# Expert stage of a macaron block: one TensorE signal per step, and a pipeline two steps deeper

## What was changed

TensorE's four semaphores of a step become one, `stepped`, raised by the last instruction of a step; ScalarE waits on it for all four kinds of result, and the helpers `multiplied`, `a_turned` and `summed` say at which count each is there. Within a step s TensorE now multiplies the up weights of s first, then turns the rows of s + 2 (before: s + 1), the activations of s - 2 (before: s - 1), and makes the down product of s - 4 (before: s - 2). Turned rows and activations get four buffers where they had two, in space that other stages use. ScalarE and VectorE take the activations' high and low halves first in a step. GpSimd scatters the result of s - 5 behind the gather of s + 4, where it scattered that of s - 2. The gate is written into `second`, since `slot_gate` has only four steps; the expert numbers of the down product are kept in four more registers. The matmuls and their operands' sizes are as before.

```diff
+def multiplied(s):
+    return s + 4
+def a_turned(s):
+    return s + (7 if isinstance(s, int) and s == NP - 1 else 6)
+def summed(s):
+    late = s - NP + 4 if isinstance(s, int) else -1
+    return s + 8 if late < 0 else NP + (5, 7, 8, 9)[late]
...
-        act_v = area(3592, 2, 2, I)
+        act_v = [area(at, 2, I) for at in (3592, 4104)]
+        act_v += [raw_c[:, at:at + 2 * I].rearrange("p (u i) -> p u i", u=2) for at in (0, 2 * I)]
+        xTs = [[t[:, b] for b in range(2)] + [w[:, b, :].rearrange("p (u c t) -> p u c t", u=2, c=KC) for b in range(KC)]
+               for t, w in zip(xT, qk_w)]
...
-                self.gu, self.glu, self.act = s("gu"), s("glu"), s("act")
-                self.a_T, self.a_hi, self.a_lo = s("a_T"), s("a_hi"), s("a_lo")
-                self.y_ps, self.y_sb = s("y_ps"), s("y_sb")
+                self.stepped, self.glu, self.act = s("stepped"), s("glu"), s("act")
+                self.a_hi, self.a_lo = s("a_hi"), s("a_lo")
+                self.y_sb = s("y_sb")
...
-                    if s >= 2:
-                        scatter(s - 2)
-                for s in range(NP - 2, NP):
+                    if s >= RING + 1:
+                        scatter(s - RING - 1)
+                for s in range(NP - RING - 1, NP):
                     scatter(s)
...
                 def a_hi(s, b):
-                    act.wait_ge(l.a_T, s + 1)
-                    wait(act, l.y_ps, s - 1)
+                    act.wait_ge(l.stepped, a_turned(s))
+                    if not (isinstance(s, int) and s < 2):
+                        act.wait_ge(l.stepped, summed(s - 2))
...
-                    act.wait_ge(l.gu, s + 1)
+                    act.wait_ge(l.stepped, multiplied(s))
...
                 def y_out(s, k, rounds):
-                    act.wait_ge(l.y_ps, s + 1)
+                    act.wait_ge(l.stepped, summed(s))
...
-                                                   scale=slot_gate[:, k, u:u + 1])
+                                                   scale=second[:, bass.ds(s * 2 + u, 1)])
                         if late or u == 1:
                             ins.then_inc(l.y_sb, 1)
                 def step(s, d, it):
-                    b = (1 + d) % 2
-                    if not (isinstance(s, int) and s + 1 >= NP):
-                        x_hi(s + 1, 1 - b)
+                    b, static = (1 + d) % 2, isinstance(s, int)
+                    if not (static and s < 2):
+                        a_hi(s - 2, b)
+                    x_hi(s + 2, (d + 3) % 4)
                     pair_glu(s, b)
-                    a_hi(s - 1, 1 - b)
-                    if not (isinstance(s, int) and s < 2):
-                        y_out(s - 2, (d + 3) % RING, it - (d == 0))
-                x_hi_tile(0, 0)
-                x_hi_tile(0, 1)
+                    if not (static and s < 4):
+                        y_out(s - 4, (d + 1) % RING, it - (d < 3))
+                x_hi_tile(0)
+                x_hi_tile(1)
                 x_hi(1, 1)
                 pair_glu(0, 0)
+                x_hi(2, 2)
...
+                def keep_names(k):
+                    for kept, r in zip(down_names[k % 2], names[k]):
+                        pe.reg_mov(kept, r)
...
+                def up(s, k, u, e):
+                    b = k % 2
                     if isinstance(s, int) and s == 0:
                         pe.wait_ge(l.x_lo, u + 1)
                     elif u == 0:
                         pe.wait_ge(l.x_lo, turned(s))
+                        wait(pe, l.act, s - 1)
...
-                    if u == halves(s) - 1:
-                        ins.then_inc(l.gu, 1)
...
                 def step(s, d, it):
-                    b, last = (1 + d) % 2, isinstance(s, int) and s + 1 >= NP
-                    if not last:
-                        x_transpose(s + 1, 1 - b, (d + 2) % RING, it + (d + 2) // RING)
-                    e = named((d + 1) % RING)
-                    up(s, b, 0, e[0])
-                    if not last:
-                        load_names(s + 1, (d + 2) % RING)
-                    if halves(s) == 2:
-                        up(s, b, 1, e[1])
-                    a_transpose(s - 1, 1 - b)
-                    if not (isinstance(s, int) and s < 2):
-                        down(s - 2, b, named((d + 3) % RING))
+                    k, b, static = (d + 1) % 4, (d + 1) % 2, isinstance(s, int)
+                    e = named(names[k])
+                    up(s, k, 0, e[0])
+                    if not (static and s < 3):
+                        keep_names((d + 2) % RING)
+                    load_names(s + 1, (d + 2) % RING)
+                    up(s, k, 1, e[1])
+                    ins = x_transpose(s + 2, b, (d + 3) % RING, it + (d + 3) // RING)
+                    if not (static and s < 2):
+                        ins = a_transpose(s - 2, (d + 3) % 4)
+                    if static and s == 4:
+                        pe.wait_ge(bias_split, 1)
+                        pe.wait_ge(dn_lo, E)
+                    if not (static and s < 4):
+                        ins = down(s - 4, b, named(down_names[b]))
+                    ins.then_inc(l.stepped, 1)
                 load_names(0, 0)
                 load_names(1, 1)
                 x_transpose_tile(0)
                 keep_running(6)
                 x_transpose_tile(1)
-                e = named(0)
+                e = named(names[0])
                 up(0, 0, 0, e[0])
-                x_transpose(1, 1, 1, 0)
+                x_transpose(1, 1, 1, 0).then_inc(l.stepped, 1)
                 up(0, 0, 1, e[1])
-                pe.wait_ge(bias_split, 1)
-                pe.wait_ge(dn_lo, E)
+                x_transpose(2, 0, 2, 0).then_inc(l.stepped, 1)
...
-                    down(s, s % 2, named(s % RING))
-                x_transpose(NP - 1, 1, (NP - 1) % RING, (NP - 1) // RING)
-                e = named((NP - 2) % RING)
-                up(NP - 2, 0, 0, e[0])
+                    down(s, s % 2, named(names[s % RING])).then_inc(l.stepped, 1)
+                e = named(names[(NP - 2) % RING])
+                up(NP - 2, 2, 0, e[0])
+                keep_names((NP - 5) % RING)
                 load_names(NP - 1, (NP - 1) % RING)
+                up(NP - 2, 2, 1, e[1])
+                a_transpose(NP - 4, 0)
+                down(NP - 6, 0, named(down_names[0])).then_inc(l.stepped, 1)
+                up(NP - 1, 3, 0, named(names[(NP - 1) % RING])[0])
                 a_transpose(NP - 3, 1)
+                down(NP - 5, 1, named(down_names[1])).then_inc(l.stepped, 1)
+                a_transpose(NP - 2, 2).then_inc(l.stepped, 1)
                 down_last(NP - 4)
-                up(NP - 2, 0, 1, e[1])
+                a_transpose(NP - 1, 3).then_inc(l.stepped, 1)
                 down_last(NP - 3)
-                a_transpose(NP - 2, 0)
-                up(NP - 1, 1, 0, named((NP - 1) % RING)[0])
                 down_last(NP - 2)
-                a_transpose(NP - 1, 1)
                 down_last(NP - 1)
...
                 def gates_in(s, k):
                     for u in range(halves(s)):
-                        v.scalar_tensor_tensor(out=slot_gate[:, k, u:u + 1], in0=xg[:, k, u, H:H + 1],
-                                               scalar=sign[:, bass.ds(s * 2 + u, 1)],
-                                               in1=second[:, bass.ds(s * 2 + u, 1)], op0=ALU.mult, op1=ALU.add)
-                def x_lo_tile(b, u):
+                        gate = second[:, bass.ds(s * 2 + u, 1)]
+                        v.scalar_tensor_tensor(out=gate, in0=xg[:, k, u, H:H + 1], scalar=sign[:, bass.ds(s * 2 + u, 1)],
+                                               in1=gate, op0=ALU.mult, op1=ALU.add)
...
                 def step(s, d):
-                    b = (1 + d) % 2
-                    if not (isinstance(s, int) and s + 1 >= NP):
-                        x_lo(s + 1, 1 - b, (d + 2) % RING)
-                    activate(s, b)
-                    a_lo(s - 1, 1 - b)
+                    if not (isinstance(s, int) and s < 2):
+                        a_lo(s - 2, (1 + d) % 2)
+                    x_lo(s + 2, (d + 3) % 4)
+                    activate(s, (1 + d) % 4)
```

More of the change, by code:

```diff
@@ L198, in build @@
         parity = sb("parity", [P, NS], U32)
-        slot_gate = sb("slot_gate", [P, RING, 2], F32)
         gidx = sb("gidx", [P, NS], U32)
@@ L412, in load_folded @@
                 sp.dma_start(dst[0:1, 0, :], w_bias.rearrange("(a o) -> a o", a=1)).then_inc(loaded, 16)
-            sp.wait_ge(L[0].x_T, turned(RING))
+            sp.wait_ge(L[0].stepped, turned(RING))
             for w, w_bias, c in ((Wq, bq, 0), (Wk, bk, H)):
@@ L715, in experts, with x_hi_tile, x_hi @@
             def experts(l):
-                def x_hi_tile(b, u):
-                    act.wait_ge(l.x_T, u + 1)
-                    nc.scalar.activation(xT[0][:, b, u],
+                def x_hi_tile(u):
+                    act.wait_ge(l.stepped, u + 1)
```

(116 more changed lines are left out.)

## What the kernel has to compute

```python
def ffn(x):                                   # 8 experts, 2 per token
    logits = x @ router_weight
    top_vals, top_idx = top_k(logits, 2)
    w[token, top_idx] = softmax(top_vals)
    gu = einsum('th,ehf->tef', x, gate_up_proj) + gate_up_proj_bias
    gate, up = gu[..., ::2], gu[..., 1::2]
    gate, up = minimum(gate, 7), clip(up, -7, 7)
    act = (up + 1) * gate * sigmoid(gate * 1.702)
    down = einsum('tei,eih->teh', act, down_proj) + down_proj_bias
    return einsum('te,teh->th', w, down)

x = x + 0.5 * ffn(layernorm(x))
x = x + attn(layernorm(x))                    # 16 heads, rope, no softmax
x = x + 0.5 * ffn(layernorm(x))
```

## Where the time went without the edit

| what | value |
|---|---|
| median of 3 runs | 781.3 us |
| profiled execution | 781.5 us, span 779.7 us |
| PE busy / PEld busy | 629.5 us (81%) / 525.1 us (67%) |
| DVE / ACT / POOL busy | 423.2 / 311.8 / 336.5 us |
| scatters (L558), gathers (L550) | 142 of 1020 ns mean, 142 of 994 ns mean |
| first gather, last gather of the program | 65.3 us, 715.2 us |
| first scatter, last scatter of the program | 92.7 us, 742.0 us |
| scatter, idle before it for ACT L750 | 117.0 us |
| 570 to 735 us: down high-half matmuls (L898) | 104, so 26 steps in 165 us |
| 570 to 735 us: PE waits before L889 and L893 | 10.7 us and 8.3 us |
| granted clock, 575 to 615 us / 615 to 635 us | 1.00 / 0.91 |
| gather, issue to landing, median and longest | 4.7 us, 9.9 us |

### Its profile

The page is one execution under the profiler, slowest core; times in us unless marked ns, Lnnn a source line. Parts: engine busy times, 40 slices in busy tenths (PEclk is TensorE's granted clock), DMA queues, the critical chain, the costliest instruction groups (busy, mean ns, idle before and its releaser), DMA issues.

```text
span 779.7 us, 12977 instructions
## 1 busy us (share of the span) xinstructions
PE 629.5 (81%) x3726; PEld 525.1 (67%) x3727; DVE 423.2 (54%) x1031; ACT 311.8 (40%) x626; POOL 336.5 (43%) x364
## 2 busy tenths in 40 slices
PE   3977989787988979789998993888888888988800
PEld 2744877676876867768887992767676777876700
DVE  7685643444434435477766886554444434444446
ACT  3776443333324424366653442243333434333400
POOL 7005656565655564233321000346565565665400
PEclk9999999999999989999999997799999999999955
DMA  8931322222222231445533521122222222222179
GB/s 328 362 87 55 90 94 77 63 87 72 73 86 68 67 87 43 140 144 162 161 114 104 160 91 34 35 68 76 74 68 87 67 85 69 80 80 74 49 273 373
DMA packets 51033, 85.97 MB, mean 110 GB/s; under 512 B 15636, under 2 KB 31427, under 8 KB 50486
## 3 DMA queue, kind: packets, MB, share of 16 engines
q1 hardware_dynamic: 20406, 41.71, 15.9%
q0 software_dynamic: 13664, 35.42, 14.8%
q10 hardware_dynamic: 16928, 8.41, 3.6%
HBM read 51.95 MB, written 35.39 MB: 112 GB/s over the span
## 4 chain that ended last, share of the span: by engine, by line
PE 51%; another core or an unknown queue 21%; DVE 10%; ACT 7%; issue 5%; DMA 5%; POOL 0%; ACTq 0%; DVEq 0%; SPq 0%; POOLq 0%
PE ps L900 11%; PE ps L898 10%; PE ps L899 9%; PE ps L889 7%; PE ps L1167 4%; DMA work<-y_dram 3%; PE ps L923 3%; PE ps L893 2%; ACT work L750 2%; DVE xs L1562 2%; PE ps L949 2%; DVE aT_lo L1513 2%; ACT aT_hi L733 1%; PE ps L915 1%
## 5 line engine op out<-in xcount | busy, mean ns | idle before, releaser
L558 POOL DMA_INDIRECT y_dram<-work,sidx x142 | 144.8, 1020 | 158.9 <-ACT work L750 117.0
L550 POOL DMA_INDIRECT work<-xn_dram,gidx x142 | 141.1, 994 | 47.9 <-issue 42.6
L889 PE MATMUL ps<-cst,work 128*128 128x128 f32 x688 | 108.4, 281 | 36.0 <-DVE aT_lo L1513 26.5
L898 PE MATMUL ps<-up_hi,xT_hi 128*128 x284 | 120.2, 423 | 8.9 <-issue 7.3
L889 PEld LDWEIGHTS ps<-cst,work 128*128 128x128 f32 x688 | 83.6, 144 | 58.0 <-issue 37.6
L1521 DVE TENSOR_SCALAR work<-ps 128x512 f32<-128x512 f32 x72 | 48.9, 679 | 132.2 <-ACT work L740 72.8
L900 PE MATMUL ps<-up_hi,xT_lo 128*128 x284 | 112.4, 396 | 5.9 <-issue 5.7
L899 PE MATMUL ps<-up_lo,xT_hi 128*128 x284 | 112.5, 396 | 2.3 <-issue 2.3
L740 ACT ACTIVATE work<-ps 128x512 f32<-128x512 f32 x72 | 43.1, 598 | 146.7 <-remote 85.9
L898 PE MATMUL ps<-dn_hi,aT_hi 128*128 x284 | 97.3, 343 | 0.0
L750 ACT ACTIVATE work<-ps,slot_gate 128x256 f32<-128x256 f32 x142 | 59.6, 471 | 84.8 <-PE ps L900 56.1
(11 more groups left out here) (188 smaller groups left out, 1112.9 us busy)
## 6 DMA issues: line engine op xcount, KB each, us to landing
work<-y_dram SPq DMA_DIRECT2D x32, 512.0 KB, 4.2
xs<-L_attn_x SPq DMA_DIRECT2D x4, 1024.0 KB, 6.0
up_lo<-L_ffn_gate_up_proj SPq DMA_DIRECT2D x8, 512.0 KB, 6.6
work<-q_dram SPq DMA_DIRECT2D x16, 256.0 KB, 2.7
out<-xs SPq DMA_DIRECT2D x16, 256.0 KB, 5.9
xn_dram<-work SPq DMA_DIRECT2D x16, 255.0 KB, 5.9
xn_dram<-work ACTq DMA_DIRECT2D x16, 255.0 KB, 2.2
q_dram<-work ACTq DMA_DIRECT2D x15, 256.0 KB, 2.2
```

The source lines that it names most:

```text
L550: pool.indirect_dma_start(xg[:, k, u, 1:H + 1], None, xn_dram[n], bass.IndirectOffsetOnAxis(ap=gidx[:, 2 * s + u:2 * s + u + 1], axis=0)). ...
L558: pool.indirect_dma_start(y_dram[n], bass.IndirectOffsetOnAxis(ap=sidx[:, 2 * s + u:2 * s + u + 1], axis=0), ysb[:, k, u, :], None, bounds ...
L889: ins = nc.tensor.transpose(ps[:, bank, k:k + P], src[:, u, c * P:(c + 1) * P], ident)
L898: nc.tensor.matmul(out, st_hi, mv_hi, start=start, stop=False)
```

## A guess before measuring

It took TensorE's matmul time and GpSimd's almost equal DMA rate as the bound, at 5.6 us a step; 0.8 us times 36 steps times two layers saves 58 us, about 4 us is given back: 727 us, range 706 to 752 us.

## Timing with the edit

Change in run time: +1.4%.

The changed kernel takes 790.3 us (median of 10 runs, 786.3 to 793.5) where the kernel before takes 779.3 us (10 runs); the ratio is 1.0139 with a 95% interval of 1.0102 to 1.0177, so the kernel became slightly slower, by more than the noise. It was forecast to take 727 us.

What follows compares the result with a forecast made beforehand.

Steps and rivals of the forecast that it cites:

- the waits in a step: Expert stages: 1.1 to 1.6 us of each step are waits between engines and stretches at the lower clock that come with them.
- the term of 0.8 us saved in each of 72 steps: Expert stages: each step gets 0.8 us shorter, times 36 steps times two layers, 58 us in all.
- The matmul time of a step: TensorE in the expert stages: one step's matmuls and transposes need 5.26 us at full clock.
- GpSimd's rate: GpSimd in the expert stages: four DMAs at 1.0 us plus 0.30 us between them are 5.2 us a step.
- The term "5.6 us": Step time expected after the change, as TensorE and GpSimd, so close to each other, won't be dense: 5.6 us.
- One signal per step falls into slack: ScalarE behind TensorE: the single signal's latency is hidden; four pieces need about 2.7 us and their bank is wanted only later.
- The price of the deeper start and end: Expert stages: the longer start and end of the deeper pipeline give back about 4 us.
- The forecast of how it could turn out slower: Expert steps: evictions bunch behind one signal, gathers come late, 6.35 grows to 6.9 us, ending at 820 us; slower by over 2%: 0.03.

## Review

### Why the prediction was wrong

**The main cause.** The forecast was 727 us, the median is 790.3 us against 779.3 us. The step that failed is the belief that the waits in a step (1.1 to 1.6 us of it) are latencies of the pipeline, which more depth hides; it gave the term of 0.8 us saved in each of 72 steps, 58 us. While GpSimd issues indirect DMAs one after another, TensorE's signals become visible late: in the changed kernel 24 of 68 steps by 1.3 to 5.1 us. GpSimd works off eight DMAs in 10.4 to 10.7 us, the signal that falls in the last third appears about when they end, ScalarE then works through four pieces, of which the last evicts the result, and GpSimd, which has waited 2.7 us for it, starts the next eight. That is 13.4 us for two steps with the new order and depth; it was 13.7 us before. With the rows fetched by SyncE instead (consecutive rows, so that the output is that of other rows), GpSimd issues pairs with gaps, no signal is late, the changed kernel took 704.5 us, and a step takes 5.2 us. With scatters to scratch in the freed places it took 804.1 us and 27 of 68 signals were late again; with additions in them it took 703.8 us and none was. So the series of indirect DMAs is the cause, and not the rows' path or GpSimd's being busy; and it is not the amount of traffic, as 94 GB/s went with no late signal and 77 GB/s with the late ones.

**The matmul time of a step** was put at 5.26 us from the rows of before. That was right: 5.2 to 5.3 us a step is what the changed kernel shows with the series gone, at a full clock from 130 to 250 us.

**GpSimd's rate** was put at 5.2 us a step, and taken as a second limit beside the 5.26 us, to be met at 5.6 us. The rate is right (eight DMAs in 10.4 to 10.7 us are 5.2 to 5.3 us a step), but it was treated as a queue with slack on both sides. In fact GpSimd runs ahead, then waits for an eviction, and its burst is what delays the eviction. The term "5.6 us" measured 6.67 us in the first layer (130 to 250 us) and 6.2 us in the second (106 high-half matmuls of the down product from 570 to 735 us, 104 before). The 0.8 us was moreover the distance of 5.6 to the 6.35 us of the second layer and was used for both, though 6.84 us had been read in the first.

**One signal per step falls into slack.** With TensorE's four signals of a step put back in the changed kernel it took 791.6 us (ratio 1.0212, interval 1.0142 to 1.0281, against 1.0139), so merging them cost nothing that can be seen, as was said. It can't be told from this that there was slack: the signals are late in either kernel, and the signal's own arrival is what the prediction missed. The trace of before had it: ScalarE idle 5.21 us before an instruction that waits for TensorE alone, with "remote" as the releaser, and 85.9 us before that instruction in all. "Another core or an unknown queue" had 21% of the chain that ended last on a kernel of one core, and neither entered the prediction.

The Trainium skill, "TensorE: Matmul & The Clock Gate", section "The cost: per-tile semaphore tail", says that increments by the matmuls of tiles serialize, with 26.3 ns for each in its model. An estimate from that page for three fewer in each of 72 steps is 5.7 us, or 0.7%. No run here shows it: the medians with four signals and with one are 1.2 us apart, and the intervals of the two ratios overlap.

**The price of the deeper start and end** was put at about 4 us for both layers. With the series out of the way it can be read alone: with the rows fetched by SyncE the changed kernel took 704.5 us and the kernel before 695.5 us, so the change costs 9.0 us there. From the first up to the last down product the two layers take 1.6 and 1.9 us longer, and the last scatter starts 4.5 us after the last down product instead of 1.6 us, together 9.3 us. So this term was about half of what it measured. In the two original kernels the stretch from first up to last down product is 229.6 and 234.3 us (235.5 and 234.9 us before), and the later last scatter takes back 3.0 us a layer. The two expert layers together are thus 0.5 us shorter, and don't explain that the profiled span is 3.5 us longer (783.2 and 779.7 us). About 4 us lie outside them: the first up product starts at 80.2 us instead of 77.8, and 1.5 us more pass between the last scatter of the first layer and the first up product of the second. With rows by SyncE neither differs between the two kernels by over 0.1 us, so it isn't shown that the change makes them. The medians lie 11 us apart, because the profiled execution of the changed kernel (785.0 us) is among its faster ones and that of the kernel before (781.5 us) is above its median; where the rest of that difference goes stays open.

**The forecast of how it could turn out slower** (evictions bunch behind the single signal and block the bank) was not what happened: with the four signals put back, and the evictions no longer bound to one, the kernel took as long (791.6 us).

### What to carry to other kernels

Before deepening a pipeline, read what ends the waits of the engine that consumes TensorE's results: if it waits for TensorE and the profile names no releaser, compare the end of the signalling matmul with the start of the consumer, and look at what GpSimd is issuing at that time. Keep GpSimd's indirect DMAs in short groups with something between them, and give every transfer that doesn't need an index to another queue. In this kernel the gathers do need one, and no run here has both the right rows and the shorter series, so the 695.5 us of the kernel before with its rows fetched by SyncE are a measure of what the series costs and not a kernel to use. A deeper pipeline pays once for its start and its end in every stage; here, with nothing held back, TensorE was never idle from 130 to 250 us at either depth, so the two steps more returned nothing that the counts can show (777 and 774 matmuls) and cost 9.3 us over the two layers.

### What the runs showed of the hardware that was not expected

A series of GpSimd's indirect DMA instructions slows the other engines. In series of eight (10.4 to 10.7 us) in the changed kernel, TensorE's semaphore updates that fall in the first 2.5 us are punctual (0.1 us to the consumer), and those 6.5 to 8.2 us in come 1.3 to 5.1 us late. In a series of forty (52 us) beside attention, in the kernel before, TensorE ran 2.18 us of 20, one wait of ScalarE was 27.7 us, and the kernel became 51.5 us longer although no other engine waited for the series. In pairs with a gap or with additions between them, with the rows fetched by SyncE, no signal of 68 was late. What in the chip does the holding stays open: whether it is the instructions on GpSimd or the transfers that they start on their queue, whether it holds updates or the issue of instructions as well, and what length of series it needs.

The Trainium skill, "SBUF — State Buffer", section "SBUF: two separate sides", says that a DMA cannot be slowed by a compute operation, nor the other way round, as the two use separate ports of the memory. The bytes in flight here agree with it: with 94 GB/s and the rows fetched by SyncE, TensorE was never idle for 120 us. It doesn't follow that DMAs issued by GpSimd cost the other engines nothing. While forty of them were issued, TensorE ran 2.18 us of 20, and that this comes from the ports of that memory no run here shows.
